# The root of the slot attention's RMS norm moved from GpSimd's power to ScalarE's exp(-0.5 ln), with a new global order

### What does this kernel compute?

```python
# per batch element: x is 256 x 128, H = 8 heads of DK = 16, M = 64 slots
q, k, v = silu(x @ Wq), silu(x @ Wk), x @ Wv
log_f = log_sigmoid(x @ Wf1 @ Wf2);  s = 1 - exp(log_f)
ov = gated_slot_attention(q, k, v, s, log_f)         # softmax over slots between two scans
og = (ov * sigmoid(x @ Wg1 @ Wg2)).reshape(b, n, H, DK)
og = og * rsqrt(mean(og * og, axis=-1, keepdims=True) + 1e-5)   # the root of this case
x = layernorm(x + (og.reshape(b, n, d) * norm_w) @ Wo)
# then: x + attention(16 heads) ; + mixture of 8 gelu experts, top 2 gated ; layernorm
```

### What does the change do?

The addition and the power on GpSimd are gone. ScalarE takes ln(ms + epsilon) with the epsilon as bias, and then exp of -0.5 times that, in a step og of its own; so the root now has a place in ScalarE's order, too. The list is another one throughout. W0.w0 and W0.w1 are groups of matmuls on TensorE without a use for the result; w0 stands earlier than before and w1 later.

```diff
 SCHEDULE = """
...
-A2.ht0 A2.ht1 A2.ht2 B0.sc2 B0.sc3 A2.ok0 B0.sc4 B0.sc5 A2.ok1 B0.sc6 B0.sc7 A2.softmax0 B0.sc8 B0.sc9 A2.softmax1
-A2.qet0 A2.qet1 B0.sc10 B0.sc11 A2.r0 A2.r1 B0.mt A2.ov0 A2.ov1 A2.og B0.s0 B0.s1 B0.s2 B0.s3 B0.s4 B0.av0 B0.s5 B0.s6
...
-B0.pr2 A3.pt0 B0.nh2 M0.up0 A3.gp B1.nht M0.up1 M0.up2 A3.y0 A3.y1 A3.pt1 B0.lg B1.pqk A3.dv A3.yt0 B0.gate A3.yt1
-M0.up3 A3.kty0 A3.kty1 A3.kty2 M0.up4 M0.up5 A3.ht0 A3.ht1 M0.up6 B1.sc0 B1.sc1 M0.up7 B1.sc2 A3.ht2 B1.sc3 A3.ok0
...
+A0.ov0 A0.ov1 A0.og A0.ot A0.pr A0.x1 A1.qet1 A2.proj A1.r0 A1.r1 B0.x1c A2.gf A2.kt A1.ov0 A1.ov1 B0.nht A1.og A2.pt0
+A2.gp A2.y0 A2.y1 A2.pt1 B0.pqk A2.dv A1.ot A1.pr A2.yt0 A2.yt1 A1.x1 B0.sc0 B0.sc1 A2.kty0 A2.kty1 B0.sc2 A2.kty2
...
+B0.sc10 A2.qet1 B0.sc11 A2.r0 B0.mt A2.r1 A2.ov0 A2.ov1 B0.s0 B0.s1 B0.s2 B0.s3 B1.x1c W0.w1 A2.og B0.s4 B0.av0 B0.s5
...
+B0.pr2 A3.pt0 B1.nht B0.nh2 A3.gp B0.lg M0.up0 M0.up1 A3.y0 A3.y1 A3.pt1 B1.pqk M0.up2 A3.dv A3.yt0 A3.yt1 M0.up3
+B0.gate M0.up4 B0.gt A3.kty0 A3.kty1 A3.kty2 A3.ht0 M0.up5 B1.sc0 B1.sc1 A3.ht1 M0.up6 M0.up7 B1.sc2 B1.sc3 A3.ht2
...
+M0.up11 B1.sc10 B1.sc11 A3.r0 A3.r1 M0.up12 B1.mt M0.up13 M0.up14 A3.ov0 M0.up15 B1.s0 A3.ov1 B1.s1 A3.og M0.b2 B1.s2
...
@@ ScalarE
+            def og_(a):
+
+                L = lane[a]
+                act.wait_ge(s_ms_ready, nth(a))
+                X.activation(L.rstdg[:], L.ms[:].rearrange("p t h -> p (t h)"), ACT.Ln, bias=epsdk[:, 0:1]).then_inc(s_ms_log, 1)
+                act.wait_ge(s_ms_log, nth(a))
+                X.activation(L.rstdg[:], L.rstdg[:], ACT.Exp, scale=-0.5).then_inc(s_ms_root, 1)
...
@@ GpSimd
-            def og_(a):
-
-                L = lane[a]
-                pool.wait_ge(s_ms_ready, nth(a))
-                own(P.tensor_tensor(L.rstdg[:], L.ms[:].rearrange("p t h -> p (t h)"), epsdk[:], ALU.add))
-                P.tensor_tensor(L.rstdg[:], L.rstdg[:], neghalf[:], ALU.pow).then_inc(s_ms_root, 1)
```

More of the change, by code:

```diff
@@ L65 @@
 SCHEDULE = """
[L66 to L70, removed]
@@ L71 @@
-A2.ht0 A2.ht1 A2.ht2 B0.sc2 B0.sc3 A2.ok0 B0.sc4 B0.sc5 A2.ok1 B0.sc6 B0.sc7 A2.softmax0 B0.sc8 B0.sc9 A2.softmax1
-A2.qet0 A2.qet1 B0.sc10 B0.sc11 A2.r0 A2.r1 B0.mt A2.ov0 A2.ov1 A2.og B0.s0 B0.s1 B0.s2 B0.s3 B0.s4 B0.av0 B0.s5 B0.s6
-B0.s7 A2.ot B0.s8 B0.av1 A2.pr B0.s9 B0.s10 B0.av2 B0.s11 A2.x1 A3.proj B0.av3 B1.x1c B0.tr0 B0.tr1 B0.at A3.gf A3.kt
-B0.pr2 A3.pt0 B0.nh2 M0.up0 A3.gp B1.nht M0.up1 M0.up2 A3.y0 A3.y1 A3.pt1 B0.lg B1.pqk A3.dv A3.yt0 B0.gate A3.yt1
-M0.up3 A3.kty0 A3.kty1 A3.kty2 M0.up4 M0.up5 A3.ht0 A3.ht1 M0.up6 B1.sc0 B1.sc1 M0.up7 B1.sc2 A3.ht2 B1.sc3 A3.ok0
@@ L76 @@
[L76 to L85, removed]
@@ L86 @@
-M1.down12 B2.pr2 B3.s4 B3.av0 B3.s5 B3.s6 M1.down13 M1.down14 B3.s7 B3.s8 B3.av1 B3.s9 B2.nh2 B3.s10 M1.down15 B2.lg
-B3.av2 B3.s11 M2.up0 M2.up1 B3.av3 M1.end0 M2.up2 M2.up3 B3.tr0 M2.up4 M2.up5 B3.tr1 M2.up6 M2.up7 B3.at B2.gate
-M1.end1 M2.up8 M2.up9 B3.pr2 M2.up10 M2.up11 M2.up12 M2.up13 B3.nh2 M2.up14 M2.up15 B2.gt B3.lg M2.b2 M2.down0
+A0.proj A1.proj A0.gf A0.kt A0.pt0 A1.gf A0.gp A1.kt A1.pt0 A1.gp A0.y0 W0.w0 A0.y1 A0.pt1 A1.y0 A1.y1 A1.pt1 A0.dv
+A0.yt0 A0.yt1 A0.kty0 A0.kty1 A0.kty2 A1.dv A0.ht0 A1.yt0 A1.yt1 A0.ht1 A0.ht2 A1.kty0 A1.kty1 A0.ok0 A1.kty2 A1.ht0
@@ new lines @@
+A1.ht1 A0.ok1 A1.ht2 A1.ok0 A0.softmax0 A0.softmax1 A1.ok1 A1.softmax0 A0.qet0 A0.qet1 A0.r0 A1.softmax1 A1.qet0 A0.r1
+A0.ov0 A0.ov1 A0.og A0.ot A0.pr A0.x1 A1.qet1 A2.proj A1.r0 A1.r1 B0.x1c A2.gf A2.kt A1.ov0 A1.ov1 B0.nht A1.og A2.pt0
+A2.gp A2.y0 A2.y1 A2.pt1 B0.pqk A2.dv A1.ot A1.pr A2.yt0 A2.yt1 A1.x1 B0.sc0 B0.sc1 A2.kty0 A2.kty1 B0.sc2 A2.kty2
+A2.ht0 A2.ht1 B0.sc3 A2.ht2 B0.sc4 A2.ok0 B0.sc5 B0.sc6 A2.ok1 B0.sc7 B0.sc8 B0.sc9 A2.softmax0 A2.softmax1 A2.qet0
+B0.sc10 A2.qet1 B0.sc11 A2.r0 B0.mt A2.r1 A2.ov0 A2.ov1 B0.s0 B0.s1 B0.s2 B0.s3 B1.x1c W0.w1 A2.og B0.s4 B0.av0 B0.s5
@@ new lines @@
+A2.ot B0.s6 B0.s7 A2.pr B0.s8 B0.av1 B0.s9 B0.s10 B0.av2 B0.s11 A2.x1 A3.proj B0.av3 B0.tr0 B0.tr1 B0.at A3.gf A3.kt
+B0.pr2 A3.pt0 B1.nht B0.nh2 A3.gp B0.lg M0.up0 M0.up1 A3.y0 A3.y1 A3.pt1 B1.pqk M0.up2 A3.dv A3.yt0 A3.yt1 M0.up3
+B0.gate M0.up4 B0.gt A3.kty0 A3.kty1 A3.kty2 A3.ht0 M0.up5 B1.sc0 B1.sc1 A3.ht1 M0.up6 M0.up7 B1.sc2 B1.sc3 A3.ht2
+A3.ok0 A3.ok1 B1.sc4 B1.sc5 A3.softmax0 A3.softmax1 M0.up8 M0.up9 B1.sc6 B1.sc7 A3.qet0 A3.qet1 M0.up10 B1.sc8 B1.sc9
+M0.up11 B1.sc10 B1.sc11 A3.r0 A3.r1 M0.up12 B1.mt M0.up13 M0.up14 A3.ov0 M0.up15 B1.s0 A3.ov1 B1.s1 A3.og M0.b2 B1.s2
@@ new lines @@
+M0.down0 B1.s3 M0.down1 M0.down2 M0.down3 M0.down4 B1.s4 B1.av0 B1.s5 B1.s6 A3.ot M0.down5 B1.s7 A3.pr B1.s8 B1.av1
+B1.s9 B2.x1c B1.s10 B1.av2 B1.s11 M0.down6 B1.av3 B2.nht M0.down7 B1.tr0 M0.down8 B1.tr1 B2.pqk B1.at M0.down9
+M0.down10 B1.pr2 M0.down11 A3.x1 M0.down12 M0.down13 B1.nh2 B3.x1c B2.sc0 B2.sc1 M0.down14 M0.down15 B2.sc2 B2.sc3
+M1.up0 M1.up1 B3.nht B1.lg B2.sc4 B2.sc5 M1.up2 M1.up3 B2.sc6 B2.sc7 B3.pqk B2.sc8 B2.sc9 M1.up4 M1.up5 M1.up6 M0.end0
+M1.up7 B2.sc10 B2.sc11 M1.up8 M1.up9 B1.gate B3.sc0 M1.up10 M1.up11 B2.mt M0.end1 M1.up12 M1.up13 B1.gt M1.up14
@@ new lines @@
+M1.up15 B3.sc1 B2.s0 B2.s1 M1.b2 M1.down0 B3.sc2 B2.s2 B3.sc3 B2.s3 M1.down1 B3.sc4 B3.sc5 B2.s4 B2.av0 B2.s5 B3.sc6
+B2.s6 M1.down2 M1.down3 B3.sc7 B3.sc8 B2.s7 B2.s8 B2.av1 B3.sc9 B2.s9 B2.s10 B3.sc10 B3.sc11 B2.av2 B2.s11 M1.down4
+B2.av3 B3.mt M1.down5 B2.tr0 M1.down6 M1.down7 M1.down8 B2.tr1 M1.down9 B2.at B3.s0 M1.down10 M1.down11 B2.pr2 B3.s1
+B3.s2 M1.down12 B3.s3 B3.s4 B3.av0 B3.s5 B3.s6 B2.nh2 M1.down13 M1.down14 M1.down15 B3.s7 B3.s8 B3.av1 B3.s9 B3.s10
+B2.lg B3.av2 M1.end0 B3.s11 M2.up0 M2.up1 B3.av3 M2.up2 M2.up3 M1.end1 B3.tr0 M2.up4 M2.up5 B3.tr1 M2.up6 B2.gate
@@ L89 @@
+M2.up7 B3.at M2.up8 M2.up9 B3.pr2 M2.up10 M2.up11 M2.up12 M2.up13 B3.nh2 M2.up14 M2.up15 B2.gt B3.lg M2.b2 M2.down0
 M2.down1 M2.down2 M2.down3 M2.down4 M2.down5 M2.down6 M2.down7 M2.down8 M2.down9 M2.down10 M2.down11 M2.down12
-M2.down13 M2.down14 M2.down15 M3.up0 M3.up1 M3.up2 M3.up3 M3.up4 M3.up5 M3.up6 M3.up7 M3.up8 M2.end0 M2.end1 M3.up9
-M3.up10 M3.up11 B3.gate B3.gt M3.up12 M3.up13 M3.up14 M3.up15 M3.b2 M3.down0 M3.down1 M3.down2 M3.down3 M3.down4
+M2.down13 M2.down14 M2.down15 M3.up0 M3.up1 M3.up2 M3.up3 M3.up4 M3.up5 B3.gate B3.gt M2.end0 M2.end1 M3.up6 M3.up7
@@ L92 @@
+M3.up8 M3.up9 M3.up10 M3.up11 M3.up12 M3.up13 M3.up14 M3.up15 M3.b2 M3.down0 M3.down1 M3.down2 M3.down3 M3.down4
 M3.down5 M3.down6 M3.down7 M3.down8 M3.down9 M3.down10 M3.down11 M3.down12 M3.down13 M3.down14 M3.down15 M3.end0
@@ L377, in build @@
         s_ms_root = sem("ms_root")
+        s_ms_log = sem("ms_log")
         s_r1_var = sem("r1_var")
@@ L1373, in _ @@
                 ("A", "proj"): proj, ("A", "gf"): gf, ("A", "gp"): gp, ("A", "dv"): dv_, ("A", "yt"): yt,
-                ("A", "softmax"): softmax, ("A", "qet"): qet, ("A", "ot"): ot,
+                ("A", "softmax"): softmax, ("A", "qet"): qet, ("A", "og"): og_, ("A", "ot"): ot,
                 ("B", "nht"): nht, ("B", "pqk"): pqk, ("B", "mt"): mt, ("B", "s"): exps, ("B", "av"): av, ("B", "at"): at_, ("B", "nh2"): nh2,
@@ L1495, in _ @@
             in_order({
-                ("A", "proj"): proj, ("A", "pt"): pt, ("A", "dv"): dv_, ("A", "softmax"): softmax, ("A", "og"): og_,
+                ("A", "proj"): proj, ("A", "pt"): pt, ("A", "dv"): dv_, ("A", "softmax"): softmax,
                 ("A", "pr"): pr, ("B", "x1c"): x1c_, ("B", "pr2"): pr2,
```

### What does the profiler show before the change?

How to read it: one execution, slowest core, us unless ns; L and a number is a source line. 1 busy time by engine, 2 the same in 40 slices (tenths; PEclk the granted TensorE clock), 3 DMA queues, 4 the chain that set the end, 5 groups by cost and what they waited for, 6 DMA issues and landing times.

```text
span 367.3 us, 6903 instructions; the slowest of 8 cores (363.7 to 367.3 us)
## 1 busy us (share of the span) xinstructions
PE 311.5 (85%) x2808; PEld 243.1 (66%) x2808; DVE 201.3 (55%) x565; ACT 171.4 (47%) x303; POOL 86.0 (23%) x126
## 2 busy tenths in 40 slices
PE   3849997388777798569999998789999999999894
PEld 3515857265664666338757887677879877996694
DVE  0444695343869623547995448789553425442133
ACT  1595221146311136559745742378652678318600
POOL 2839423343432031520120310710000001000000
PEclk9998997588789759969999999999999999999999
DMA  6300000000149000000200002002000000000000
GB/s 168 83 0 2 2 2 4 0 29 2 35 143 355 28 0 17 0 0 21 66 2 4 2 3 78 10 3 83 19 2 4 0 2 14 3 2 15 0 2 14
DMA packets 7835, 11.17 MB, mean 30 GB/s; under 512 B 700, under 2 KB 7036, under 8 KB 7548
## 3 DMA queue, kind: packets, MB, share of 16 engines
q1 hardware_dynamic: 7804, 10.74, 9.7%
HBM read 6.97 MB, written 0.52 MB: 20 GB/s over the span
## 4 chain that ended last, share of the span: by engine, by line
PE 59%; DVE 21%; ACT 14%; issue 2%; POOL 1%; DMA 1%; POOLq 0%; SPq 0%; ACTq 0%; DVEq 0%
PE ps L508 55%; ACT hx L1368 4%; DVE nmax_attn L1111 3%; ACT L1368 2%; DMA k_proj<-in_k_proj 1%; DVE arena L990 1%; DVE arena L991 1%; ACT L1251 1%; DVE arena L986 1%; PE ps L789 1%; DVE arena L979 1%; POOL arena L1464 1%; DVE at_attn L905 1%; DVE arena L998 1%; DVE acc L1200 1%
## 5 line engine op out<-in xcount | busy, mean ns | idle before, releaser
L508 PE MATMUL ps<-arena 64*64 64x64 f32 (+11 forms) x890 | 57.1, 259 | 7.0 <-DVE arena L926 3.3
L508 PE MATMUL ps<-fc2s,hx 128*128 128x128 f32 x512 | 61.2, 276 | 0.2
L508 PEld LDWEIGHTS ps<-fc2s,hx 128*128 128x128 f32 x512 | 59.2, 192 | 1.0 <-DVE acc L1200 0.6
L1368 ACT ACTIVATE hx<-ps,fc1bs 128x256 f32<-128x256 f32 x128 | 53.1, 471 | 13.1 <-PE ps L508 12.4
L508 PEld LDWEIGHTS ps<-arena 64*64 64x64 f32 (+5 forms) x890 | 41.2, 148 | 17.7 <-issue 11.3
L1200 DVE SCALAR_TENSOR_TENSOR acc<-ps,gatesm,acc 128x128 f32<-128x128 f32 x64 | 22.3, 350 | 41.5 <-PE ps L508 41.3
L508 PE MATMUL ps<-nx2T_attn,fc1s 128*128 128x256 f32 x128 | 32.8, 395 | 1.5 <-ACT nx2T_attn L1349 0.7
L508 PE MATMUL ps<-QK_attn 96*128 96x128 bf16 (+3 forms) x192 | 28.9, 257 | 3.3 <-DVE nmax_attn L1111 2.6
L508 PE MATMUL ps<-k_masks 128*128 128x256 bf16 (+1 forms) x96 | 30.8, 321 | 0.0
L1326 ACT ACTIVATE pT_attn<-ps 128x512 f32<-128x512 f32 x36 | 20.3, 597 | 17.3 <-PE ps L508 17.1
L508 PEld LDWEIGHTS ps<-nx2T_attn,fc1s 128*128 128x128 f32 x128 | 23.3, 196 | 6.4 <-ACT hx L1368 2.4
(11 more groups left out here) (328 smaller groups left out, 531.4 us busy)
## 6 DMA issues: line engine op xcount, KB each, us to landing
QK_attn<-pT_attn SPq DMA_DIRECT2D x18, 128.0 KB
fc1s<-in_fc SPq DMA_DIRECT2D x1, 2048.0 KB, 9.6
fc2s<-in_fc SPq DMA_DIRECT2D x1, 2048.0 KB, 13.8
arena<-arena SPq DMA_DIRECT2D x6, 128.0 KB
k_gates<-in_k_gates SPq DMA_DIRECT2D x1, 517.0 KB, 6.8
out_dram<-xo SPq DMA_DIRECT2D x4, 128.0 KB, 1.8
arena<-in_x_T SPq DMA_DIRECT2D x3, 128.0 KB, 2.7
arena<-in_x_tok SPq DMA_DIRECT2D x3, 128.0 KB, 2.1
```

The costliest lines, as they stand in the source:

```text
L508: return nc.tensor.matmul(o, l, r, start=start, stop=stop, skip_group_check=onto)
L1368: last = X.activation(hx[:, e, f, :], bank[6 + (u + 1) % 2][:, k * N:(k + 1) * N], ACT.Gelu, bias=fc1bs[:, e * FC + f:e * FC + f + 1])
```

### How long did it take before?

| what | before |
|---|---|
| time, median of 3 | 371.11 us (370.03 to 391.29) |
| profiled execution | 369.5 us, span 367.3 us |
| PE busy | 311.5 us, 85% |
| DVE busy | 201.3 us, 55% |
| ACT busy | 171.4 us, 47% |
| POOL busy | 86.0 us, 23% |
| chain that ended last | PE 59%, DVE 21%, ACT 14%, issue 2%, POOL 1% |
| busy tenths of PE in 40 slices | 3849997388777798569999998789999999999894 |
| granted clock of PE in 40 slices | 9998997588789759969999999999999999999999 |

### Faster or slower?

Change in run time: -0.76%.

The changed kernel takes 368.09 us (median of 20 runs) where the kernel before took 370.72 us (median of 20). The ratio is 0.9924, with a 95% interval of 0.9899 to 0.9949, so about 2.8 us are gained. The profiled execution spans 364.2 us on its slowest core (367.3 before). Executions with a lower granted clock on one die, or over 1.5% above the fastest of the same kernel, are left out of every ratio.

The account below looks back on a forecast made before the run. The prediction put TensorE's 4.66 us wait at the first root on the path that sets the end, with TensorE over 90% busy from 210 us. Terms -1.5 + 1 - 2 - 0.5 = -3 us gave 368.0 us, range 363.5 to 372.0.

Parts of the forecast that it names:

- A0's root gains 1.5 us: At the first root, ScalarE's ln, load and exp take 1.7 us in place of GpSimd's 3.2: 1.5 us gained.
- A1's tables cost nothing extra: At A1's root, the new order puts it right behind A2's ln, so its table loads add no time.
- A2 and A3 lose 1 us together: Two loads, 2.6 us, fall where ScalarE also feeds TensorE with exps; at 47% busy, 1 us lost for both.
- Grouping gp and lg ahead of the gelus gains 2 us: After 160 us, the grouping takes one pair of loads, 2 x 1.28 us, off the chain: 2 us gained.
- The clock gives 0.5 us: Near 66 us, TensorE's shorter idle may keep its clock up earlier (0.58 from 60 to 80 us): 0.5 us gained.
- After 210 us: From 210 us on, TensorE is over 90% busy and nothing changes.
- The way to the other side: ScalarE stands at A2's and A3's og, ready exps behind it, and TensorE drains: 2 to 3 us each, about 373 us.

### Why was the prediction right in its number and wrong in its steps?

**The number.** 368.0 us were forecast (363.5 to 372.0) and 368.09 us measured. The sum was -1.5 us for A0's root, +1 us for A2's and A3's, -2 us for a pair of table loads and -0.5 us for the clock. The largest term had the wrong sign, two others were too small, and what made the gain, the order of some steps near 80 us, was in none of them. The agreement is mostly luck.

**The main cause.** The order makes the gain, and one stretch of it suffices. With the old order and the old root, but A1's last steps (the matmuls r and ov and the gating og) moved ahead of A2's pt0 and gp (gp is four long matmuls and the exps behind them), the kernel took 0.9921 of the time before (0.9894 to 0.9948), 2.9 us less; the whole change gave 0.9924. The new order with GpSimd's power for every root took 0.9922 (0.9881 to 0.9962). In the trace VectorE stood idle 3.44 us ahead of A1's og on six cores and 5.1 us on two, since TensorE did A2's gp first (1.98 us of matmuls, or 3.5 us where the clock was at half), and then A2's next step waited behind A1's og. With these steps moved VectorE waits 1.14 us there. The prediction never looked at this swap, though it stood in the diff.

**A0's root gains 1.5 us: right where it stands, not shown at the end.** From the gating to the multiply by the root 3.70 us pass in place of 5.12 us, on every core: 1.42 us (ln, load and exp took 1.83 us where 1.7 were forecast). But this holds only where the order leaves ScalarE free: in the old order the same step took 4.76 us. And little of it is left further on. In the same new order, from A0's og to B0's first exps 63.3 us pass on the median core of the changed kernel (63.6 on average) and 62.8 us with GpSimd's root (64.5 on average). With ScalarE's root for A0 and A1 alone, in the new order, the kernel took 0.9874 of before (0.9847 to 0.9901), against 0.9922 (0.9881 to 0.9962) with GpSimd's root for all four. That would be 1.8 us, but the two intervals overlap, and the median core ended at 362.0 and 361.1 us: the difference comes from executions of the latter in which one or two of the eight cores lost some 6 us to the clock. Whether the root's place keeps cores from that is open.

**A1's tables cost nothing extra: right.** In the changed kernel A1's ln follows A2's without a load (81.39 us), and the 1.28 us load behind it, for exp, is the one that A2's gp needs in any case.

**A2 and A3 lose 1 us together: too small.** With GpSimd's power put back for these two alone, the changed kernel took 0.9874 in place of 0.9924, so they cost about 1.8 us (1.4 us on the median core). At A2 the answer of ScalarE came 5.10 us after VectorE began to wait, and that of GpSimd 3.32 us. On the page a power of 2.92 us stands beside two activations of 0.2 to 0.3 us; at a busy ScalarE the latter come with a queue of exps and two loads, 1.28 us each, for each root.

**Grouping gp and lg ahead of the gelus gains 2 us: this step failed, by its sign.** The old kernel with this grouping alone took 1.0071 of its time (1.0044 to 1.0098), 2.6 us more. The prediction read a pair of loads on the chain as a price that falls away. One load of 23 went, and the grouping also puts gp's matmuls (3.78 us) ahead of the first expert's, so the first gelu starts 3.5 us later. The whole new list, which has this grouping, loses time in the same place: with GpSimd's root, 56.1 us pass from A2's x1 to B1's mt under it, and 54.7 us where it ends at B0's first exps and the old order follows, as before. How much of that is the grouping in this list no run separates.

**The clock gives 0.5 us: right in direction, too small, and in another place.** From 60 to 80 us the mean clock rose from 0.58 to 0.71 of full speed (slowest core of each kernel). But the greater part lies at 120 to 132 us. In all but one core before, 0.76 to 0.78 was granted from 120 to 126 us and then half speed (1.2 GHz; one core had 0.53). With A1's output early most cores had 0.91 to 1.00 there, and 88 matmuls took 3.77 us in place of 4.97 us (core 0 of each). What TensorE did before differs little: in both kernels it stands idle 2.14 us for B0's maxima and then runs short groups. The Trainium skill (TensorE: Matmul & The Clock Gate, What's actually happening) says that the clock has two levels, set by recent activity, and that the moment of the change varies; the trace agrees as to the levels, and the cores of one run show different moments. So this part of the gain may depend on where the stalls happen to fall. How the 2.9 us divide between the swap's own effect (1.4 us to A1's x1) and the clock (1.5 us behind B0's mt) was read from timelines and not isolated by a run. The clock also takes some of the gain back: on three cores of the changed kernel the clock stayed full for 20 us behind A0's x1, and A0's x1 to A1's x1 took 27 us; on the other five it was 0.57 or 0.58 from 8 to 12 us behind A0's x1, and the same way took 29 us. Before it took 29.5 us on five cores whose clock stayed full.

**After 210 us: right in effect, misread.** The prediction said that TensorE is over 90% busy from 210 us on and that nothing changes there. The trace before shows 83 to 85% from 220 to 248 us. From B1's mt (196.2 us before, 193.1 in the changed kernel) to the end the median core took 169.1 and 169.8 us, so nothing was gained there indeed.

**The way to the other side.** The prediction named ScalarE standing at A2's and A3's og, 2 to 3 us each. It did not happen in the new order, which puts A2's og behind four steps of exps. In the old order it did: ScalarE waited 6.30 us at A2's og with the first exps behind it, and the kernel took 1.0155 of the time before, 5.7 us more. So the new order is what makes ScalarE's root bearable; it is not what makes it pay.

**On tables.** The Trainium skill (ScalarE: Activation LUTs, Table sets: the hidden batching unit) says that ln and then exp need one load, as one set holds both. In this kernel every root shows a load of 1.28 us between its ln and its exp, so the measurement decides here: each root among exps costs two loads.

### What carries over to other kernels?

When a change moves an operation and refits a global order with it, run the old operation in the new order, and the new one in the old, before either gets the credit: here the order was worth -0.8%, the move on top of it 0%, and the move without the order +1.6%. Where the slowest of several cores sets the time, look at the spans of all of them before a difference of 1% is put down to a change: one core that loses 6 us to the clock hides what the others gained. In a list that every engine runs in order, look for a step that could be done while its engine waits: a short step that stands behind a long wait, and ahead of the next link of the chain, is worth moving first. A table load on the chain is not a price that can be struck out; ask what must run first to be rid of it. A small operation belongs on the engine that is free at that moment, even where it takes 3 us there and 0.3 us elsewhere, so the engine may differ from one use to the next.

### What did the runs show that had not been expected?

- One swap of fifteen steps near 80 us changed TensorE's granted clock at 120 to 126 us from 0.78 (six of eight cores; 0.76 and 0.88 on the others) to 0.91 or more on seven of eight, with the same steps there, about 1 us earlier.
- The cores of one run differ. In the changed kernel the way from A0's x1 to B0's first exps took 52.5 us on three cores and 54 to 57 us on the others, and the three with 52.5 us had the highest mean clock (0.941 to 0.946) and the shortest spans (360.7 to 361.9 us).
- With the new order and GpSimd's root, twelve executions took either 364.8 to 365.9 us or 369.7 to 370.4 us and nothing between.
- The power on 16 values for each partition took 2.91 us in GpSimd (3.24 us one time in four), and on 2 values 0.70 us.
- An activation with a bias read from memory took 0.31 us, and one of the same size without it 0.21 us.
